# Two reordered projection stages, and expert weights loaded and halved one stage ahead

### Which function is being tuned?

```python
h = _layernorm(x, axis=-1) * (1 + ca) + sa          # both layers
q, k, v = x @ Wq.T, x @ Wk.T, x @ Wv.T              # per head
q, k = rope(q), rope(k)
# second layer only: unit length per head, q scaled by qk_temp
q = q / norm(q).clip(1e-12) * qk_temp;  k = k / norm(k).clip(1e-12)
...
logits = xt @ gate_w                                # 8 experts, the best 2 per token
buf = zeros(E, cap, D).at[e, pos_c].set(xt * keep)  # tokens scattered to their expert
h = gelu(einsum("ecd,edf->ecf", buf, w1) + b1[:, None, :])
y = einsum("ecf,efd->ecd", h, w2) + b2[:, None, :]
y = y + gelu(buf @ wd) @ wu                         # adapter, rank 32
sh = gelu(xt @ sw1 + sb1) @ sw2 + sb2               # shared expert
sh = sh + gelu(xt @ swd) @ swu
out = routed + 0.2 * sh
```

### What was edited?

In the projections the norm gets two buffers for centred and squared (`deep` = 2), the mean its own PSUM bank, and the products two rotating PSUM buffers instead of three. The order on TensorE, VectorE and ScalarE is new, and small products stand between the two halves (c = 0, 1) of the large ones. In the mixture, the rows stage now loads the shared expert's weights and halves them and the first batch of h; the shared stage loads the first routed expert's weights and halves them after the scatter, in memory that held the rows; the experts stage starts with its rows.

```diff
-    def pe_var(self, pe, b):
+    def pe_var(self, pe, b, tiles=range(QT)):
...
-        ps_x = [ps(pre + f"ps_x{t}", [P, S]) for t in range(ROT)]
+        ps_x = [ps(pre + f"ps_x{w}", [P, S]) for w in range(2)]
-        norm = TokenNorm(k, pre + "ln", ..., ones)
+        norm = TokenNorm(k, pre + "ln", ..., ones, 2)
...
-                    wait(pe, s_free, ROT * (b - 1) + t + 1)
+                        wait(pe, s_free, m - 1)
...
                 for b in range(B):
-                    product(b, 0)
-                    if b + 1 < B:
-                        norm.pe_var(pe, b + 1)
-                    product(b, 1)
-                    if b + 1 < B:
-                        norm.pe_wide(pe, b + 1)
-                    if unit and b > 0:
-                        spread(b - 1, 0)
-                    if b > 0:
-                        turn_v(b - 1)
-                    product(b, 2)
-                    if unit and b > 0:
-                        spread(b - 1, 1)
-                    if unit:
-                        head_sums(b, 0)
-                    if b + 2 < B:
-                        norm.pe_mean(pe, b + 2)
-                    if unit:
-                        head_sums(b, 1)
-                    if unit and b > 0:
-                        spread(b - 1, 2)
-                    if unit:
-                        head_sums(b, 2)
+                    more, old = b + 1 < B, unit and b > 0
+                    product(b, 0, 0)
+                    if old:
+                        head_sums(b - 1, 2, range(QT))
+                    elif more:
+                        norm.pe_var(pe, b + 1, FRONT)
+                    product(b, 0, 1)
+                    if more:
+                        norm.pe_var(pe, b + 1, range(QT) if old else BACK)
+                    if b + 2 < B:
+                        norm.pe_mean(pe, b + 2)
+                    if unit:
+                        head_sums(b, 0, FRONT)
+                    product(b, 1, 0)
+                    if unit:
+                        head_sums(b, 0, BACK)
+                    if b > 0:
+                        turn_v(b - 1)
+                    product(b, 1, 1)
+                    if old:
+                        spread(b - 1, 0, range(QT))
+                    if more:
+                        norm.pe_wide(pe, b + 1)
+                    if unit:
+                        head_sums(b, 1, FRONT)
+                    product(b, 2, 0)
+                    if unit:
+                        head_sums(b, 1, BACK)
+                    if old:
+                        spread(b - 1, 1, FRONT)
+                    product(b, 2, 1)
+                    if old:
+                        spread(b - 1, 1, BACK)
+                        spread(b - 1, 2, range(QT))
...
                 for b in range(B):
                     turn(b, 0)
-                    if unit and b > 0:
+                    if old:
                         invert(b - 1)
-                    if b + 1 < B:
+                    if b + 2 < B:
+                        norm.dve_centre(dve, b + 2)
+                    if more:
                         norm.dve_diag(dve, b + 1)
                     turn(b, 1)
-                    if unit and b > 0:
+                    if more:
+                        norm.dve_scale(dve, b + 1)
+                    if old:
                         to_unit(b - 1, 0)
-                    if b + 1 < B:
-                        norm.dve_scale(dve, b + 1)
+                        to_unit(b - 1, 1)
                     turn(b, 2)
-                    if unit and b > 0:
-                        to_unit(b - 1, 1)
+                    if old:
                         to_unit(b - 1, 2)
-                    if b + 2 < B:
-                        norm.dve_centre(dve, b + 2)
...
 def phase_rows(...)
+                for dst, name in ((w1, "sw1"), (w2, "sw2")) + small:
+                    sp.dma_start(dst.ap(), ins[name]).then_inc(s_w, 16)
...
+                    if b == 1:
+                        act.wait_ge(s_w, 16 * (2 + len(small)))
+                    if b in (1, 2, 3):
+                        dst, src = (w1, w2, h of batch 0)[b - 1]
+                        act.copy(dst[0][:, :, :], src).then_inc(s_high, 1)
...
 def phase_shared(...)
+                for w, name in enumerate(("w1", "w2")):
+                    wait(sp, s_raw_low, 2 * w)
+                    sp.dma_start(raw[:, :], ins["exp_" + name][0:1]...).then_inc(s_raw, 16)
...
+                act.wait_ge(s_send, 16 * TOP * TT)
+                act.wait_ge(s_small, 16 * 4)
+                act.copy(expert["wd_2"][0]..., expert["wd"]...)
+                act.copy(expert["wu_3"]..., expert["wu"]...)
                 for u in range(2):
+                    act.wait_ge(s_raw, 16 * (u + 1))
+                    for q in range(2):
+                        act.copy(piece(u, q, 0), raw_part(q)).then_inc(s_raw_high, 1)
                     one(B - 2 + u, u, u == 1)
...
 def phase_experts(...)
+                sp.sem_inc(s_w[0], 16 * WEIGHTS)
                 for u in range(2):
-                    load_weights(u, u)
                     load_rows(u, u)
+                load_weights(1, 1)
...
-                act.wait_ge(s_w[0], 16 * WEIGHTS)
-                high_small(0)
-                for piece in range(CHUNKS):
-                    high(0, piece)
+                act.sem_inc(s_small_high, SMALL)
+                act.sem_inc(s_w_high, CHUNKS)
```

More of the change, by code:

```diff
@@ L305, in act_square @@
         act.activation(self.sq[w][:, :, :], self.xc[w][:, :, :], ACT.Square).then_inc(self.s_squared, 1)
-    def pe_var(self, pe, b):
-        pe.wait_ge(self.s_squared, b + 1)
-        wait(pe, self.s_std, b)
-        for q in range(QT):
+    def pe_var(self, pe, b, tiles=range(QT)):
+        if 0 in tiles:
+            pe.wait_ge(self.s_squared, b + 1)
+            wait(pe, self.s_std, b)
+        for q in tiles:
             for c in range(DT):
@@ L457, in _, with product @@
             def _(pe):
-                def product(b, t):
-                    if t == 0:
-                        pe.wait_ge(norm.s_h, b + 1)
-                    wait(pe, s_free, ROT * (b - 1) + t + 1)
[L463 to L468, removed]
+                FRONT, BACK = range(QT // 2), range(QT // 2, QT)
+                def product(b, t, c):
+                    m = ROT * b + t
+                    if c == 0:
+                        if t == 0:
+                            pe.wait_ge(norm.s_h, b + 1)
+                        wait(pe, s_free, m - 1)
+                        if t == 1:
+                            wait(pe, s_vT, b)
+                    lhs = wq[:, c, t * P:(t + 1) * P] if t < DT else wkv[:, c, :]
+                    mm = pe.matmul(ps_x[m % 2][:, :], lhs, h[b % 2][:, c, :], start=(c == 0), stop=(c == DT - 1))
+                    if c == DT - 1:
+                        mm.then_inc(s_prod, 1)
                 def turn_v(b):
@@ L1590, in phase_rows @@
         zero = sb("row_zero", [P, BLOCK // P * D])
+        w1, w2 = sb("shr_w1", [P, DT, FF]), sb("shr_w2", [P, FT, D])
+        (w1_2, w2_2, h2), small = shared
+        s_w, s_high, s_low = (k.sem("row_" + n) for n in ("shared_in", "shared_high", "shared_low"))
         s_gate, s_ones, s_lg, s_rows, s_kept, s_logits = (k.sem("row_" + n) for n in (
@@ L1608, in _ @@
                 pool.memset(zero[:, :], 0.0).then_inc(s_zero, 1)
+                for n, (dst, src) in enumerate(((w1_2, w1[:, :, :]), (w2_2, w2[:, :, :]), (h2, h[:, :, batch(0)]))):
+                    pool.wait_ge(s_high, n + 1)
+                    pool.tensor_tensor(dst[1][:, :, :], src, dst[0][:, :, :].bitcast(FP32), ALU.subtract).then_inc(s_low, 1)
             @block.tensor
@@ L1678, in _, with phase_shared @@
                         norm.dve_centre(dve, b + 3)
-def phase_shared(k, ins, h, h_rows, logits, weight, slot_to, slot_from):
+def phase_shared(k, ins, h, h_rows, logits, weight, slot_to, slot_from, shared, expert):
     nc = k.nc
@@ L1723, in phase_shared, with piece, raw_part @@
         EARLY = 2
+        def piece(w, q, part):
+            return expert["halves"][2 * w + part][:, q * FF:(q + 1) * FF]
+        def raw_part(q):
+            return raw[:, q * FF:(q + 1) * FF]
         def low_h(eng, b, u):
@@ L1766, in _ @@
                 pool.wait_ge(s_send, 16 * TOP * TT)
+                pool.wait_ge(s_small_high, 1)
+                pool.tensor_tensor(expert["wd_2"][1][:, :, :], expert["wd"][:, :, :], expert["wd_2"][0][:, :, :].bitcast(FP32),
+                                   ALU.subtract).then_inc(s_small_low, 1)
+                for w in range(2):
+                    for q in range(2):
+                        pool.wait_ge(s_raw_high, 2 * w + q + 1)
+                        pool.tensor_tensor(piece(w, q, 1), raw_part(q), piece(w, q, 0).bitcast(FP32), ALU.subtract).then_inc(s_raw_low, 1)
             @block.tensor
@@ L1786, in down, with one @@
                     mm.then_inc(s_down, 1)
-                def one(b, u, first=False):
```

(49 more changed lines are left out.)

131 lines of the change are left out of this document (69 added, 62 removed).

### Where does the old version spend its time?

How to read it: one execution, slowest core, us unless ns; L and a number is a source line. 1 busy time by engine, 2 the same in 40 slices (tenths; PEclk the granted TensorE clock), 3 DMA queues, 4 the chain that set the end, 5 groups by cost and what they waited for, 6 DMA issues and landing times. The chain is left out here.

```text
span 2708.0 us, 43742 instructions
## 1 busy us (share of the span) xinstructions
PE 2310.3 (85%) x16000; PEld 1491.2 (55%) x16000; DVE 1663.4 (61%) x2622; ACT 1205.3 (45%) x1731; POOL 865.4 (32%) x1226
## 2 busy tenths in 40 slices
PE   6758888888887799998995997878996999999952
PEld 4421221222121477775563765566775999999951
DVE  2768999999996533333763664553333666666634
ACT  1325888888887043442332333034542333333310
POOL 0441111111110022221443111006703666666556
PEclk9777999999999899999875999889997999999985
DMA  4452222222221200000233443430202222222124
GB/s 162 146 178 83 72 68 66 72 68 68 70 68 55 78 1 0 0 0 23 92 104 109 134 133 113 146 118 10 101 14 92 76 77 76 77 76 76 40 64 150
DMA packets 164917, 213.66 MB, mean 79 GB/s; under 512 B 24784, under 2 KB 123760, under 8 KB 161648
## 3 DMA queue, kind: packets, MB, share of 16 engines
q1 hardware_dynamic: 158576, 194.21, 22.1%
q0 software_dynamic: 6144, 16.79, 2.0%
HBM read 110.14 MB, written 99.61 MB: 77 GB/s over the span
## 5 line engine op out<-in xcount | busy, mean ns | idle before, releaser
L993 DVE TENSOR_REDUCE att_top<-att_ps_m 128x1 f32<-128x512 f32 x1024 | 635.6, 684 | 30.6 <-PE att_ps_m L903 29.5
L979 ACT ACTIVATE att_prob<-att_ps_s 128x1024 f32<-128x1024 f32 x512 | 502.9, 1024 | 94.1 <-PE att_ps_s L921 94.1
L903 PE MATMUL att_ps_m<-att_kx,att_qx 56*128 56x512 bf16 x1024 | 331.3, 393 | 87.4 <-DVE att_top L993 73.6
L921 PE MATMUL att_ps_s<-att_qx,att_kx 59*128 59x512 bf16 x1024 | 319.4, 387 | 2.1 <-ACT att_prob L979 1.8
L903 PEld LDWEIGHTS att_ps_m<-att_kx,att_qx 56*128 56x128 bf16 x1024 | 81.4, 93 | 421.8 <-DVE att_top L993 349.7
L2157 POOL TENSOR_TENSOR exp_hid_low<-exp_hid,exp_hid_high 128x256 fp32r<-128x256 f32 x320 | 245.5, 791 | 208.4 <-DVE exp_hid_high L2190 208.4
L933 PE MATMUL att_ps_o<-att_prob,att_v 128*32 128x512 f32 x2048 | 273.6, 606 | 0.8 <-ACT att_prob L979 0.5
L2190 DVE CAST exp_hid_high<-exp_hid 128x256 fp32r<-128x256 f32 x320 | 132.1, 424 | 135.5 <-ACT exp_hid L2120 133.8
L124 PE MATMUL exp_ps_h<-exp_x_low,exp_w_high 128*128 128x256 f32 x640 | 193.7, 303 | 2.8 <-POOL exp_w_low L2146 2.8
L2120 ACT ACTIVATE exp_hid<-exp_ps_h,exp_b 128x256 f32<-128x256 f32 x320 | 152.2, 476 | 87.7 <-PE exp_ps_h L126 80.2
L837 POOL TENSOR_TENSOR att_neg<-att_zero,att_top 128x16 f32<-128x16 f32 x64 | 14.2, 221 | 543.4 <-DVE att_top L993 543.4
(11 more groups left out here) (282 smaller groups left out, 5282.9 us busy)
## 6 DMA issues: line engine op xcount, KB each, us to landing
o_rows<-att_o SPq DMA_DIRECT2D x96, 256.0 KB, 2.2
exp_w<-in_exp_w SPq DMA_DIRECT2D x16, 1024.0 KB
att_qx<-q_parts SPq DMA_DIRECT2D x128, 112.0 KB
q_parts<-prj_parts SPq DMA_DIRECT2D x16, 768.0 KB, 3.6
att_qx<-q_parts SPq DMA_DIRECT2D x32, 384.0 KB
expert_rows<-row_zero SPq DMA_DIRECT2D x42, 256.0 KB, 3.0
exp_rows<-expert_rows SPq DMA_DIRECT2D x42, 256.0 KB
expert_out<-exp_y SPq DMA_DIRECT2D x40, 256.0 KB
```

What stands on the lines that cost most here:

```text
L903: pe.matmul(bank(step)[:, :], qx[u][lo:lo + DOT, jj, q * P:(q + 1) * P], kx[u][lo:lo + DOT, :], start=True, stop=True).then_inc(s_unit, 1)
L921: mm = pe.matmul(ps_s[half][:, j % HALF, :], kx[u][lo:lo + FULL, kt * P:(kt + 1) * P], qx[u][lo:lo + FULL, j // TILES, :], start=True, sto ...
L979: act.activation(prob[:, kt % 2, HALF * half:HALF * (half + 1), :], ps_s[half][:, :, :], ACT.Exp, scale=SCALE).then_inc(s_prob, 1)
L993: dve.tensor_reduce(top[n % 2][:, col:col + 1], bank(("top", UNITS * n + m))[:, :], AX.X, ALU.max).then_inc(s_top, 1)
```

### How long did it take before?

| | before |
|---|---|
| median of three runs | 2709.3 us |
| profiled execution, its time | 2709.85 us |
| its span | 2708.0 us |
| mean granted TensorE clock | 0.921 of full speed |
| PE busy | 2310.3 us (85%) |
| VectorE (DVE) busy | 1663.4 us (61%) |
| ScalarE (ACT) busy | 1205.3 us (45%) |
| GpSimd (POOL) busy | 865.4 us (32%) |

### Did it help?

Slower: a run takes 1.8% more time than it did.

The kernel after takes 2761.24 us, the median of four runs (2744.16 to 2765.9), against 2709.35 us (2703.29 to 2710.38) for the kernel before beside it: ratio 1.0185, 95% interval 1.0138 to 1.0232. It is 52 us slower; 73 us faster was forecast. The profiled execution of after took 2758.47 us, with a span of 2756.7 us and a mean granted clock of 0.903 (before: 2708.0 us and 0.921).

What follows compares the result with a forecast made beforehand. TensorE was taken to pace the second projections and VectorE to become the bound in the first. Gains of 25 + 18 + 17 + 13 = 73 us gave 2709 - 73 = 2636 us, range 2612 to 2662.

Steps and rivals of the forecast that it cites:

- A period near 18 us instead of 21.8: Second projections: with the norm's square made a batch earlier, each batch takes near 18 us; 25 us gained over seven periods.
- VectorE becomes the bound, near 13.5 us: First projections: with the same chain shortened, VectorE sets the pace at near 13.5 us per batch; 18 us gained.
- strongest way to the other side: Projections: two product buffers and longer queues wait on VectorE's reads, losing about 5 us per batch over 16; about 2720 us.
- The copies give back 2 us: Rows stage: ScalarE copies put there, about 5 us, may give back 2 us, leaving 17 us gained for the shared expert.
- About 19 us go: Start of the shared stage: loading and halving the shared expert's weights now lie under the rows stage, saving about 19 us.
- The first routed expert, 13 us: Start of the experts stage: with weights ready, up products start at 2061 instead of 2074.42; 13 us gained.
- The new splitting in the last shared batches: Shared stage, last two batches: the added splitting falls into idle time of ScalarE and GpSimd.

### Why was the prediction wrong?

The kernel was forecast to become 73 us faster and became 52 us slower, 2761.2 against 2709.4 us. The gains where the mixture's stages meet came almost as forecast (32.5 us in the profiled execution); the two projection stages lost 61 us there where 43 were to be gained, and the rows stage lost 28.

- **The main cause: with small products put between the halves of the large ones, TensorE runs more of the projections at 1.2 GHz.** With the two halves of every product put together again, the small products that stood between them behind, and nothing else changed, the kernel took 2712.1 us, 49 us less; with the whole projection function of before put back it took 2705.4, 56 us less. Most of it was busy time of the same instructions: TensorE's fell from 124.75 to 107.50 us in the first projections and from 186.49 to 161.17 in the second, its idle time changed by +2 and -9 us.

  In the first projections the waits on the scaled h stayed (2.84 us before a product in the kernel after, 2.78 us in that run), but at best a product's four matmuls then took 1.98 us instead of about 4.1 (two took 2.08 and 2.05), at a granted clock of 1.00 instead of 0.50. That held behind two of six such waits in mid-stage; with the others the clock was half for some 34 us in these six batches, against some 61 us in six batches of the kernel after and some 41 us in six of the kernel before. The first stage's mean clock was 0.83 before, 0.70 after, and 0.78 with whole products; the second's 0.77, 0.73 and 0.81.

  The Trainium skill, in TensorE: Matmul & The Clock Gate, section Part 1: The HAM clock gate, says that the clock is throttled by default and released by activity; the trace agrees in so far as the clock came back with TensorE busy throughout (0.50 at 138 us, 1.00 at 142 us in the kernel after). Why the two orders were granted different clocks at about the same waits is open: no run tested which property of the stream counts, and the kernel before, whose products are whole, also ran at half clock for about 7 us in each batch behind waits of 2.6 to 3.2 us. The forecast took the busy time of TensorE and its clock of 0.78 as given, and never asked what the new order would do to the clock.
- **"A period near 18 us instead of 21.8" in the second projections failed.** It was 27.33 us, and the stage took 286.0 us instead of 235.0. The wait on the norm's square did go (5.3 us in total before), but it had been small; the sums of the heads' squares, now asked for around the next large product, waited 25.3 us (1.5 before), and TensorE's busy time rose from 163.5 to 186.5 us at a clock of 0.73 (0.77 before). With those sums one product later the kernel took 2745.4 us: that wait fell to 7.5 us, and waits on GpSimd's scales and VectorE's turned heads grew by 15.4 us.
- **"VectorE becomes the bound, near 13.5 us" in the first projections failed.** The period was 19.23 us and the part 9.7 us longer, not 18 shorter. The chain wasn't shortened: TensorE's 20.2 us of waits on the norm's square became 23.6 us of waits on the scaled h. Even with whole products the period was 14.3 us in two batches and the part 220.1 us, against 222.0 to 225.6 in the five profiled executions with the order of before: TensorE and VectorE take turns on one chain (norm, scaled h, product), and neither is full (107.50 and 108.77 of 149 us busy).
- **The forecast's strongest way to the other side, too few product buffers and longer queues at 5 us per batch, had the loss in the right stages but not by its mechanism.** Its price was 80 us over 16 batches; with the whole projection function of before put back the kernel took 2705.4 us, so the new projections cost 56. Two product buffers were kept in the run with whole products, which took all but about 7 of those 56 us back, and among TensorE's waits in the second projections of the kernel after is none for a product buffer to be read; nothing shows a larger price for the buffers, though they weren't tried alone.
- **"The copies give back 2 us" in the rows stage failed: the stage grew by 27.9 us** (70.2 to 98.1). It wasn't ScalarE's copies but GpSimd's subtractions, the first of them 4.50 us long: under it VectorE's diagonal took 4.72 instead of 0.69 us, TensorE stopped for 2.84 us, and its clock fell from 2.4 to 1.2 GHz and stayed there for 61 us. With the low halves made on VectorE, the copies and loads left in, the stage took 71.5 us and the kernel 2731.1, though three of ten executions took 2760 us or more. The Trainium skill, in SBUF — State Buffer, section SBUF: two separate sides, says that a VectorE operation with two SBUF inputs and a GpSimd operation that reads SBUF lock each other out of a shared pair of ports for a whole instruction; the trace agrees, the diagonal ended 0.55 us behind the subtraction. The forecast counted the work that was put under the rows stage and not what it would hold up.
- **"About 19 us go" at the boundary into the shared stage: right.** The stretch became 18.1 us shorter (21.7 to 3.6).
- **The first routed expert, 13 us: right.** 14.4 us came (26.6 to 12.2). The new splitting in the last shared batches was hidden, as forecast: the shared stage took 214.3 us (212.9 before). The experts stage became another 5.7 us shorter, which no run isolated.

The sum over these stages in the profiled executions: +9.7 + 51.0 + 27.9 - 18.1 - 14.4 - 5.7 + 1.4 = 52 us; their spans differ by 48.7. With the projections of before and the low halves on VectorE, thus the mixture's changes alone, two of four executions took 2677 us, 32 us less than before, and two took 2704 and 2707.

### What carries over to other kernels?

Where TensorE waits a few microseconds per batch, judge an order of its products also by the clock it is granted: here keeping large products whole, with the small ones behind them, was worth 49 us. Compare the time of the same matmul and its clock in both traces before looking for new waits. Work moved under a stage that is paced by another chain is not free because its engine idles: ask whether a long GpSimd operation on SBUF can hold VectorE, and whether TensorE then stops. A wait taken off a chain is a gain only if the next link isn't late too; list all waits of the stage again after each move.

### What did the runs show of the hardware that wasn't expected?

- **The low clock can outlast the idle time that came before it, with TensorE busy throughout.** In the rows stage of the kernel after, TensorE was busy 43.00 of 43 us at a granted clock of 0.50, and in the kernel before with a 5.55 us pause on VectorE 80.00 of 80 us. By the Trainium skill's rule in TensorE: Matmul & The Clock Gate, section Part 1: The HAM clock gate, activity releases the clock; here a gapless stream of small fp32 products (bursts of 128x8, 128x128 and 128x512) didn't for tens of us, so the measurement decides. In the kernel before, the same stream had the clock back after about 7 us. What decides between the two is open.
- **A wait under 1 us was enough for the clock to fall.** In the rows stage it fell to 0.50 behind a wait of 0.76 us in the kernel before and 0.77 us with the mixture's changes alone, and with a pause of 3.62 us on VectorE behind a wait of 0.73 us, there for about 3 us. A wait of 2.78 us in the first projections with whole products left it at 1.00. So the length of one wait doesn't say whether the clock falls.
- **The same program goes either way there.** The kernel before took 2703 to 2717 us in 24 executions and 2738 to 2747 in 7; the clock of its profiled execution fell to 0.50 at about 1760 and was back at 1.00 at 1766, while that of a kernel with the mixture's changes alone fell at about 1757 and stayed there for 89 us. With a pause of 5.55 us on VectorE all of 10 took 2735 to 2749 us. That the longer executions without a profile lose their 33 us in this stage is inferred from the size of the step, not seen.
- **Three GpSimd operations, the first 4.5 us long, cost about 27 us.** Their own time and VectorE's delay of 4 us show little in busy shares (VectorE busy 61% and 60%); the price was in the clock of a third engine. In four profiled executions with these operations TensorE stopped for 2.84 us at the first, and the clock stayed at 0.50 from there to the end of the stage.
